# A sort by destination node in three parts: parts of 22, 45 and 37 rounds, and a triangular mask applied by VectorE

**Profiler page.** The page is one execution under the profiler, slowest core; times in us unless marked ns, Lnnn a source line. Parts: engine busy times, 40 slices in busy tenths (PEclk is TensorE's granted clock), DMA queues, the critical chain, the costliest instruction groups (busy, mean ns, idle before and its releaser), DMA issues.

```text
span 2444.8 us, 50274 instructions
## 1 busy us (share of the span) xinstructions
PE 1758.7 (72%) x12453; PEld 1384.5 (57%) x12453; DVE 1540.6 (63%) x7790; ACT 1230.6 (50%) x3975; POOL 1794.3 (73%) x1886
## 2 busy tenths in 40 slices
PE   7887777788777777787777767677786777710187
PEld 6666666666565655666666656565565566510154
DVE  9655554444466666666665457667676667549577
ACT  8554454455444455445545445444454445428722
POOL 0777777777777777777777777777777777777675
PEclk8887777776777688657777767766667656765555
DMA  3111111111315434543443224464555554447522
GB/s 74 24 26 26 26 26 26 26 26 26 89 27 118 94 64 104 117 97 69 96 87 72 42 70 89 107 136 112 131 116 128 119 125 107 94 139 288 181 50 48
DMA packets 584463, 209.37 MB, mean 86 GB/s; under 512 B 541295, under 2 KB 571306, under 8 KB 583098
## 3 DMA queue, kind: packets, MB, share of 16 engines
q1 hardware_dynamic: 524794, 170.62, 29.6%
q0 software_dynamic: 59584, 37.97, 7.3%
HBM read 87.26 MB, written 121.17 MB: 85 GB/s over the span
## 4 chain that ended last, share of the span: by engine, by line
POOL 43%; issue 24%; DMA 10%; PE 9%; DVE 9%; ACT 2%; POOLq 1%; ACTq 0%; DVEq 0%; SPq 0%
POOL sorted_rows L511 39%; DMA sorted_rows<-feat,pos 7%; DVE sc L787 4%; POOL sc L568 4%; DMA feat<-in_edge_attr 3%; PE banks L1133 3%; PE banks L1125 2%; ACT table L1281 2%; DVE sc L616 1%; PE banks L1114 1%; PE banks L1112 1%; PE banks L1104 1%; DVE picked L734 1%; PE banks L1134 1%; POOLq L509 1%
## 5 line engine op out<-in xcount | busy, mean ns | idle before, releaser
L511 POOL DMA_INDIRECT sorted_rows<-feat,pos x1629 | 1565.0, 961 | 497.7 <-issue 464.6
L1133 PE MATMUL banks<-table,work 128*128 128x98 f32 x3328 | 933.1, 373 | 1.3 <-DVE picked L720 1.3
L1125 PE MATMUL banks<-work 128*128 128x98 bf16 x1664 | 445.9, 268 | 461.8 <-ACT table L1281 461.5
L734 DVE SCALAR_TENSOR_TENSOR picked<-banks,work 128x98 f32<-128x98 f32 x1632 | 325.0, 255 | 643.7 <-PE banks L1134 639.1
L1133 PEld LDWEIGHTS banks<-table,work 128*128 128x128 f32 x3328 | 716.8, 266 | 1.6 <-DVE picked L720 1.5
L1125 PEld LDWEIGHTS banks<-work 128*128 128x128 bf16 x1664 | 204.7, 123 | 682.9 <-ACT table L1281 678.6
L1281 ACT ACTIVATE table<-banks 128x98 f32<-128x98 f32 x1664 | 422.9, 254 | 161.1 <-PE banks L1125 149.9
L787 DVE TENSOR_TENSOR_SCAN sc<-banks,xs 128x79 f32<-128x79 f32 (+3 forms) x1920 | 488.7, 327 | 2.1
L1134 PE MATMUL banks<-work,earlier 128*128 128x98 bf16 x1664 | 448.1, 269 | 0.0
L1272 ACT ACTIVATE earlier<-banks 128x512 bf16<-128x512 f32 x416 | 248.4, 597 | 353.2 <-PE banks L1114 350.8
L1268 ACT ACTIVATE loT<-banks 128x512 bf16<-128x512 bf16 x416 | 246.2, 592 | 150.4 <-PE banks L1104 135.4
(11 more groups left out here) (170 smaller groups left out, 1519.6 us busy)
## 6 DMA issues: line engine op xcount, KB each, us to landing
scanned_pairs<-sc SPq DMA_DIRECT2D x96, 416.0 KB
scanned_pairs<-sc SPq DMA_DIRECT2D x64, 448.0 KB
sorted_rows<-feat,pos POOLq DMA_INDIRECT x1661
feat<-in_edge_attr SPq DMA_DIRECT2D x415, 64.0 KB
xs<-sorted_rows SPq DMA_DIRECT2D x32, 643.5 KB, 5.5
scanned_rows<-sc SPq DMA_DIRECT2D x4, 4032.0 KB
xs<-sorted_rows SPq DMA_DIRECT2D x32, 462.0 KB, 5.6
xs<-sorted_rows SPq DMA_DIRECT2D x4, 2079.0 KB, 15.7
```

What stands on the lines that cost most here:

```text
L511: g.indirect_dma_start(rows_dram[ph], bass.IndirectOffsetOnAxis(pos[0:parts, j, k:k + 1], 0), feat[0:parts, j, k, :], None).then_inc(s_sca ...
L734: nc.vector.scalar_tensor_tensor(out=picked[:, k, :], in0=pG[:, j % 2, k * NT:(k + 1) * NT], scalar=1.0, in1=oh_hi[:, j, :, k], op0=ALU.mu ...
L1125: mm(C, oh_lo[:, j, :, k], oh_hi[:, j, :, k], start=False, stop=True, skip_group_check=True).then_inc(s_C, 1)
L1133: mm(row, loTf[:, j % 2, k, :], table[:, k % 2, :], start=True, stop=False)
```

**Timings so far.**

- median of 3 runs: 2445.99 us (2445.97 to 2447.67)
- the profiled execution: 2446.67 us, span 2444.8 us
- busy share of the span: PE 72%, weight loads 57%, DVE 63%, ACT 50%, POOL 73%
- mean granted TensorE clock: 0.69
- chain that ended last: POOL 43%, issue 24%, DMA 10%, PE 9%, DVE 9%
- scatters of the sort (L511): 1629 of the 1661; first and last start at 106.8 and 2170.9 us
- scatters of the first eight steps (L542): 32, from 62.6 to 105.6 us

**Computes.**

```python
row = edge_index[0]                       # 212,500 entries, 12,500 nodes
seg_sum = segment_sum(edge_attr, row, num_segments=N)      # edge_attr: 212500 x 32
seg_max = segment_max(edge_attr, row, num_segments=N)
cnt = segment_sum(ones((E, 1)), row, num_segments=N)
seg_mean = seg_sum / maximum(cnt, 1.0)
seg_max = where(cnt > 0, seg_max, 0.0)
h = concatenate([seg_sum, seg_max, seg_mean, u[batch]], axis=1)
h = relu(h @ W1 + b1)
out = layernorm(x + h @ W2 + b2)          # 12500 x 64
```

**Change tried.** The parts become 22, 45 and 37 rounds, with chunks of 88 and 90 rows for the two scans that overlap with placing. The second part is counted in three units of 12 tiles a round (in 20 rounds) where it was two; the third still in two units of 8. For the matches, TensorE no longer puts -1 into the bank first (a 128x512 matmul of `late`), and ScalarE no longer takes the positive part; VectorE multiplies the bank with a mask of ones above the diagonal instead, between the scans and the picks of a step (in the first eight steps, behind the picks).

```diff
-    PRS = [28, 39, 37]
+    PRS = [22, 45, 37]
...
     CQ = [0, 3, 2]
+    CR = [0, 3, 2]
...
+    def unit_of(ph, j):
+        if CR[ph] == 3:
+            return j if j < 3 else None
+        return None if j % 2 else j // 2
...
-    CH = [112, 78]
+    CH = [88, 90]
     CP = [4, 2]
...
-    LR = [28, 39]
-    SR = [14, 13]
+    LR = [22, 45]
+    SR = [11, 15]
...
-            nc.gpsimd.memset(late[:], -1.0).then_inc(s_const, 1)
+            nc.gpsimd.memset(later[:], 1.0).then_inc(s_const, 1)
...
-            g.affine_select(out=late[:], in_=late[:], compare_op=ALU.is_ge, fill=0.0, base=0,
-                            pattern=[[0, K], [-1, P]], channel_multiplier=1).then_inc(s_const, 1)
+            g.affine_select(out=later[:], in_=later[:], compare_op=ALU.is_gt, fill=0.0, base=0,
+                            pattern=[[0, K], [1, P]], channel_multiplier=-1).then_inc(s_const, 1)
...
+            def mask_matches(s, j):
+                v.wait_ge(s_eq, s + 1)
+                nc.vector.tensor_tensor(earlier[:, j % 2, :, :], pE, later[:], ALU.mult).then_inc(s_earl, 1)
...
                     if single:
                         single_tiles(s, j, i)
-                    else:
+                    if not (last and j == J - 1):
+                        mask_matches(s + 1, (j + 1) % J)
+                    if not single:
                         pick(s, j)
                         to_int(s, j, i)
...
             starts(0)
+            mask_matches(0, 0)
             nc.vector.tensor_copy(node[:, 0:R[0]], srck[:, 0:R[0]]).then_inc(s_node, 1)
...
-                mm(pE, idb[:], late[:], start=True, stop=True)
                 for k in range(K):
-                    last = mm(pE[:, k, :], loT[:, j % 2, k, :], loT[:, j % 2, k, :], start=False, stop=True,
-                              skip_group_check=True)
+                    last = mm(pE[:, k, :], loT[:, j % 2, k, :], loT[:, j % 2, k, :], start=True, stop=True)
                 last.then_inc(s_eq, 1)
...
-            def relu_matches(s, j):
-                a.wait_ge(s_eq, s + 1)
-                act(earlier[:, j % 2, :, :], pE, ACT.Relu).then_inc(s_earl, 1)
```

More of the change, by code:

```diff
@@ L53, in gnn_kernel @@
     LQ = R[0] // K - CU * UQ
-    assert 0 < LQ <= UQ and CU % 2 == 0
+    assert 0 < LQ <= UQ
     UF = CU + 1
     CQ = [0, 3, 2]
+    CR = [0, 3, 2]
     CB = [0] + [R[ph] // (CQ[ph] * K) for ph in (1, 2)]
     CN = [0, UF, UF + CB[1]]
-    CB0 = [0] + [BASE[ph] - CB[ph] // 2 for ph in (1, 2)]
-    assert all(CB[ph] * CQ[ph] * K == R[ph] and CB[ph] % 2 == 0 for ph in (1, 2))
+    CB0 = [0] + [BASE[ph] - CB[ph] // CR[ph] for ph in (1, 2)]
+    assert all(CB[ph] * CQ[ph] * K == R[ph] and CB[ph] % CR[ph] == 0 for ph in (1, 2))
+    def unit_of(ph, j):
+        if CR[ph] == 3:
+            return j if j < 3 else None
+        return None if j % 2 else j // 2
     assert CB0[1] >= SINGLE // J == 2 and CB0[2] > BASE[1]
-    CH = [112, 78]
+    CH = [88, 90]
     CP = [4, 2]
@@ L110, in gnn_kernel @@
     XB = NT // XG + 1
-    assert XB - 1 <= CB[1] // 2 and (XB - 1) * XG == NT
+    assert XB - 1 <= CB[1] // CR[1] and (XB - 1) * XG == NT
     rows_dram = [nc.dram_tensor(f"sorted_rows{h}", [ROWS[h], W], f32, kind="Internal").ap() for h in range(PH)]
@@ L138, in gnn_kernel @@
         shift = [sb(f"shift{d}", [P, P], f32) for d in range(2)]
-        late = sb("late", [P, K, P], bf16)
+        later = sb("later", [P, K, P], bf16)
         prow = sb("prow", [P, 1], i32)
@@ L227, in gnn_kernel @@
         iotak32 = early(P * K).bitcast(i32).rearrange("p (n k) -> p n k", k=K)
-        cn_lo = early(UQ * P * K).bitcast(bf16).rearrange("p (b q n k) -> p b q n k", b=2, q=UQ, k=K)
-        QH = max(HQ, LQ, CQ[1])
-        cn_hi = early(QH * NT * K).bitcast(bf16).rearrange("p (b q n k) -> p b q n k", b=2, q=QH, k=K)
+        QH = max(HQ, LQ)
+        QB = max(2 * UQ, 3 * CQ[1])
+        lo_flat = early(QB * P * K // 2).bitcast(bf16)
+        hi_flat = early(QB * NT * K // 2).bitcast(bf16)
+        cn_lo = lo_flat[:, 0:2 * UQ * P * K].rearrange("p (b q n k) -> p b q n k", b=2, q=UQ, k=K)
+        cn_hi = hi_flat[:, 0:2 * QH * NT * K].rearrange("p (b q n k) -> p b q n k", b=2, q=QH, k=K)
+        cn1_lo = lo_flat[:, 0:3 * CQ[1] * P * K].rearrange("p (b q n k) -> p b q n k", b=3, q=CQ[1], k=K)
+        cn1_hi = hi_flat[:, 0:3 * CQ[1] * NT * K].rearrange("p (b q n k) -> p b q n k", b=3, q=CQ[1], k=K)
         sg = early(SQ * K * NT).bitcast(bf16).rearrange("p (b t n) -> p b t n", b=2, t=SQ * K)
@@ L618, in hots, with count_unit @@
                                                ALU.is_equal)
-            def count_unit(u, b, c, m, mh, wait=True, late_unit=False):
+            def count_unit(u, b, c, m, mh, wait=True, ph=0):
                 if wait:
-                    v.wait_ge(s_cnt, u - 1)
-                lo, hi = (cn2_lo, cn2_hi) if late_unit else (cn_lo, cn_hi)
+                    v.wait_ge(s_cnt, u - (2 if ph == 1 else 1))
+                lo, hi = ((cn_lo, cn_hi), (cn1_lo, cn1_hi), (cn2_lo, cn2_hi))[ph]
                 hots(lo[:, b, 0:m, :, :], 0, P, c, m)
@@ L826, in sort_round @@
                         split_keys(1, j)
-                    if count is not None and j % 2 == 0:
+                    if count is not None and unit_of(count[0], j) is not None:
                         ph, c = count
-                        n = 2 * c + j // 2
-                        count_unit(CN[ph] + n, (CN[ph] + j // 2) % 2, COL0[ph] + CQ[ph] * K * n, CQ[ph], CQ[ph],
-                                   late_unit=ph == LAST)
+                        b = unit_of(ph, j)
+                        n = CR[ph] * c + b
+                        count_unit(CN[ph] + n, b, COL0[ph] + CQ[ph] * K * n, CQ[ph], CQ[ph], ph=ph)
                     if scan is not None:
@@ L931, in _ @@
                 add_b2(m)
-            with v.Fori(XB - 1, CB[1] // 2) as m:
+            with v.Fori(XB - 1, CB[1] // CR[1]) as m:
                 sort_round(CB0[1] + m, count=(1, m))
@@ L1062, in _, with count_quads @@
             clear(pS)
-            def count_quads(b, quads, counts, late_unit=False):
-                lo, hi = (cn2_lo, cn2_hi) if late_unit else (cn_lo, cn_hi)
+            def count_quads(b, quads, counts, ph=0):
+                lo, hi = ((cn_lo, cn_hi), (cn1_lo, cn1_hi), (cn2_lo, cn2_hi))[ph]
                 for q in quads:
@@ L1158, in sort_round @@
                     places(s, j, 3, first)
-                    if count is not None and j % 2 == 0:
+                    if count is not None and unit_of(count[0], j) is not None:
                         ph, c = count
-                        t.wait_ge(s_oh1, CN[ph] + 2 * c + j // 2 + 1)
-                        count_quads((CN[ph] + j // 2) % 2, range(CQ[ph]), pN, ph == LAST).then_inc(s_cnt, 1)
+                        b = unit_of(ph, j)
+                        t.wait_ge(s_oh1, CN[ph] + CR[ph] * c + b + 1)
+                        count_quads(b, range(CQ[ph]), pN, ph).then_inc(s_cnt, 1)
             t.wait_ge(s_castc, 4)
@@ L1186, in _ @@
                 sort_round(i)
-            with t.Fori(0, CB[1] // 2) as m:
+            with t.Fori(0, CB[1] // CR[1]) as m:
                 sort_round(CB0[1] + m, count=(1, m))
@@ L1193, in _ @@
                 sort_round(i)
-            with t.Fori(0, CB[2] // 2) as m:
+            with t.Fori(0, CB[2] // CR[2]) as m:
                 sort_round(CB0[2] + m, count=(2, m))
@@ L1299, in sort_round @@
                     copy_table(K * s + 2, 2)
-                    if more:
-                        relu_matches(s + 1, (j + 1) % J)
                     copy_table(K * s + 3, 3)
@@ L1335, in _ @@
             copy_T(0, 0, 1)
-            relu_matches(0, 0)
             copy_table(0, 0, 1)
```

**Effect.** Change in run time: -0.44%.

The changed kernel takes 2435.55 us (median of 6, 2434.24 to 2436.2) against 2445.98 us before (median of 6, 2444.32 to 2448.52): 10.4 us less, ratio 0.9956, 95% interval [0.9943, 0.9969]. The profiled execution took 2435.48 us, its span is 2433.5 us.

A forecast was written before the change was run, and what follows sets the result against it. The prediction took GpSimd's scatters to bound the kernel, so only time before the first scatter counts: 2446.0 - 10.7 (shorter count, net) + 2 (allowances) = 2437.3, so 2437 us, range 2431 to 2447.

The forecast's parts named there:

- That GpSimd paces the sort: Whole sort: one scatter a tile, 5.06 us a step of four tiles; work taken from TensorE and ScalarE buys nothing.
- The sum: Whole kernel: 2446.0 before, less 10.7 for the shorter count, plus 2 of allowances, gives 2437.3 us.
- larger closing unit: End of the first part's count: grows from two groups of four tiles to three, estimated to cost 0.55 us.
- A full unit: First part's count: 1.484 + 0.758 = 2.24 us of VectorE each; five fewer were to save 11.2 us.
- the two allowances against the gain: Opening steps, 1 to 2 us, and late positions in the last part, 0 to 2 us; entered together as 2 us.
- The first, 1 to 2 us: Eight opening steps: the mask, about 0.6 us a step, stands in series between last pick and next placing.
- The second, 0 to 2 us: Last part: allowance for scatters that find their positions late, with VectorE close to but below GpSimd's step.
- VectorE in the last part: Last part: 3.5 us a step plus 0.6 for the mask and about 0.26 for scans, 4.4 of 5.06 us.
- The strongest way to the other side: Last part's 128 scanning steps: VectorE exceeds 5.06 us, 0.25 more a step costs 32 us, about 2467; slower outcome's chance 0.11.

**Why the prediction was right, and what it had wrong.**

**The main cause.** The kernel became 10.4 us faster because the first scatter starts 10.0 us earlier (at 52.6 instead of 62.6 us), and it does because VectorE counts 352 instead of 448 tiles before anything can be placed: 17 full units of 20 tiles instead of 22, the count 38.1 instead of 48.5 us long. Three runs show it: with the new parts alone and the matches as before the kernel took 2434.96 us against 2445.86; with the mask alone and the old parts 2445.28, no difference that can be measured; and the changed kernel with seven wide one-hot operations put back ahead of the count, 10.6 us, took 2446.42 us and lost the whole gain.

**That GpSimd paces the sort** was said and holds. A step of four tiles takes four scatters of 1.26 us, and the number of scatters in 300 us stayed at 237 to 239 in every kernel that was run, with TensorE busy 215 to 238 us, ScalarE 119 to 150 and VectorE 147 to 289 us of the 300. So freeing ScalarE of 0.6 us and TensorE of a 128x512 matmul a step bought nothing that could be measured, as forecast. The Trainium skill, page "Perfetto Trace Analysis", section "DMA Instruction — SWDGE (GPSIMD)", says that the profiled end of such a DMA is when the last descriptor has been written and not when the data have moved. The traces here fit that: GpSimd is done with a scatter after 0.96 us, while VectorE's waits for scatters that must have landed before a slot is used again summed to 271 us. What paces the sort is GpSimd's 0.96 us a scatter, together with a pause of 0.30 us in which it waited for nothing that the profile shows; the DMA engines do not pace it, as their busy share was 0.18 in one stretch and 0.56 in another at 237 and 238 scatters.

**The sum.** The count was forecast to be 11.2 us shorter by five full units, with 0.55 back for a larger closing unit, net about 10.7. Measured at the end of the count it is 55.39 - 44.84 = 10.55 us, and 10.0 us at the first scatter. Two sizes in it were off. A full unit was taken at 2.24 us, the sum of its two durations, but operations that follow each other overlap at their ends, and a unit passed in 2.13 us ((43.78 - 1.16) / 20: VectorE's unbroken run of the last 20 full units and the closing one, of which the closing one takes 1.16 us); five of them are 10.6 us. The closing unit cost 0.47 instead of 0.55 us (0.949 + 0.759 against 0.687 + 0.555).

**What was mis-sized most** are the two allowances against the gain, which stood in the sum with 2 us together (the middles of their ranges would give 2.5).

The first, 1 to 2 us, was for the eight opening steps, where the mask stands in series. Those 32 scatters span 43.8 instead of 43.0 us, and 42.7 with the mask alone. Of GpSimd's pauses there, what exceeds the usual 0.30 us adds up to 2.5 us before and 2.5 us after, nearly all of it in the first five scatters, and the added 0.8 us is scatters that took longer by themselves (32.9 instead of 32.0 us for the 32). So the mask cost nothing there that shows. What the step left out was how much room these steps have once they run: the positions of the 32 tiles took 34.0 us before and 37.0 after, and GpSimd needs 32 x 1.26 = 40 us for them. With the mask done twice they took 41.8 us, and 3.0 us were lost up to the first scatter behind the opening. So the mechanism is real, and it begins to cost somewhere between 37.0 and 41.8 us.

The second, 0 to 2 us, was for positions that come late in the last part. Between the opening steps and the last scatter GpSimd paused for clearly longer than 0.30 us only once, where the first part's scans are joined: 1.66 us before, 1.01 after, and 3.52 us in the changed kernel with seven operations put ahead of the count, whose code is the same there. At every other scatter of the last part the position was ready.

With the 2 us of allowance taken out the forecast of 2437.3 becomes 2435.3, and 2435.55 was measured. That this is so close is in part luck, as differences of 0.5 to 3 us in single stretches come and go from one execution or kernel to the next.

**VectorE in the last part** was forecast at 4.4 us a step. It is 253.4/59.5 = 4.26, at 59.5 steps in 300 us. The mask adds 0.56 a step to the busy time (242.56 - 209.01 us over 59.5 steps with the mask alone), less than its 0.67 us, as its end overlaps the start of the next operation (by 0.08 us where the mask starts at 49.09 us, takes 0.69 and is followed at 49.70). The longer scans add 8 x 0.025 = 0.20 instead of 0.26, a figure that the forecast does not derive: in proportion to the rows it would have been 8 x 0.226 x 12/78 = 0.28. The Trainium skill, page "VectorE: DVE Perf Modes", section "The TRN2 errata — SBUF-src ops pay a fixed extra latency per instruction", gives (N+151)/0.96 ns for a tensor_tensor addition in f32, 691 ns at 512 elements. The mask, a multiplication with one f32 operand in PSUM and one bf16 operand, took 680 ns in the mean over the whole kernel and 692 ns in the first 90 us, so the trace comes within 2% of a formula that is stated for another operation.

**The strongest way to the other side**, that VectorE would not fit into a step and cost 32 us, did not come. A heavier load than the change brings was tried: with the mask done twice VectorE was busy 289 of 300 us and the number of scatters was the same 238.

**Why the mask is not even seen**: it changes what VectorE waits for. The forecast feared a new wait for TensorE's matches ahead of the picks, and that came, 100 us over the whole kernel. But the wait for TensorE ahead of the picks fell at the same time from 639 to 136 us. Together 404 us of waiting for TensorE went away, more than the 283 us of the mask operations, and the wait for slots of the ring rose from 126 to 271 us. The mask alone does the same (133 and 273 us). VectorE's new work came out of its waits, and the positions were still ready before GpSimd asked for them. Which of its two parts shortened TensorE's side, the missing matmul or ScalarE's free time, was not tried apart.

**What to carry to other kernels.**

Find the engine whose instruction count per unit of time is the same in every stage; here one row of the windows, 237 scatters in 300 us, told what five variants of the kernel would do between the first and the last scatter, 86% of the span. With such a pacer, what can be gained lies before its first instruction and behind its last, and a microsecond ahead of the first one counted in full here (10.6 us of work put back cost 10.9), while work moved among the other engines is free until one of them fills the pacer's step. Take that threshold from the trace stage by stage (34 us of positions against 40 us of scatters in the opening, 3.5 us of VectorE against 5.06 us a step later) before making an allowance for it. Look beside the averages for the places where work bunches: the pacer was late at the first scatters, at the change from single positions to four at once (2.45 us with the mask done twice) and where the scans are joined (1.0 to 3.5 us).

**What the runs showed of the hardware.**

TensorE's granted clock fell when TensorE had less to do. With the mask on VectorE, and so without the 128x512 matmul, its mean is 0.63 with the old parts (0.69 before) and 0.61 with the new ones (0.68 with the matches as before), a mix of the levels of 1.2 GHz (0.5) and 2.4 GHz (1.0); in the stretch from 1600 to 1900 us it is 0.54 against 0.65. All 25 runs of the kernel before lie between 0.66 and 0.69, all 11 with the mask alone between 0.60 and 0.63. Each of the 3328 f32 matmuls of the placing got longer with it, from 373 to 409 ns in the mean. Together with its other matmuls that makes some 155 us, so TensorE's busy time fell by only 55 us (1758.7 to 1704.0) where 215 us of matmuls had been removed. The Trainium skill, page "TensorE: Matmul & The Clock Gate", section "Part 1: The HAM clock gate (the 'warmup' mystery)", ties the clock to how busy the array is, and the direction here agrees: less work, lower clock. Here the lower clock cost no time that could be measured; what it would cost in a kernel that TensorE paces was not tried.
